# Turning the next batch's normalised input by 32-column blocks and a DRAM round trip instead of TensorE transposes

**Trace summary.** The page is one execution under the profiler, slowest core; times in us unless marked ns, Lnnn a source line. Parts: engine busy times, 40 slices in busy tenths (PEclk is TensorE's granted clock), DMA queues, the critical chain, the costliest instruction groups (busy, mean ns, idle before and its releaser), DMA issues. The chain is left out here.

```text
span 1636.4 us, 30592 instructions
## 1 busy us (share of the span) xinstructions
PE 1562.9 (96%) x9464; PEld 1374.0 (84%) x9464; DVE 1129.8 (69%) x2996; ACT 906.6 (55%) x1905; POOL 1005.4 (61%) x979
## 2 busy tenths in 40 slices
PE   7899999999999999999999999999999699999997
PEld 5788998899888988988898899889988577777776
DVE  5577676767775766676567666766767477777776
ACT  4665565665665566656565665655666344444442
POOL 3887777678676767776677677767767322222220
PEclk9999999999999999999999999999999899999999
DMA  6544545444444544454445445544454401111101
GB/s 244 168 154 142 180 147 163 142 146 151 145 135 135 164 136 137 148 163 133 147 142 155 129 145 156 158 130 146 149 164 129 126 16 38 38 38 38 38 26 39
DMA packets 170135, 207.94 MB, mean 127 GB/s; under 512 B 12023, under 2 KB 167678, under 8 KB 169726
## 3 DMA queue, kind: packets, MB, share of 16 engines
q1 hardware_dynamic: 169982, 206.12, 40.2%
HBM read 113.80 MB, written 92.27 MB: 126 GB/s over the span
## 5 line engine op out<-in xcount | busy, mean ns | idle before, releaser
L326 POOL TENSOR_SCALAR probs<-probs,inv_sum 128x512 f32<-128x512 f32 (+3 forms) x512 | 264.5, 539 | 309.1 <-DVE inv_sum L554 309.1
L403 ACT ACTIVATE probs<-probs,neg_max 128x512 f32<-128x512 f32 (+3 forms) x512 | 282.0, 552 | 258.8 <-DVE neg_max L547 258.2
L313 POOL TENSOR_TENSOR pt_lo<-pt_lo,pt_hi 128x1280 fp32r<-128x1280 f32 x128 | 378.4, 2956 | 19.5 <-ACT pt_hi L378 19.0
L523 DVE STREAM_TRANSPOSE blocks<-probs 128x384 f32<-128x384 f32 (+2 forms) x640 | 235.8, 414 | 2.5 <-POOL probs L326 2.3
L547 DVE CUSTOM_DVE_ANT_0 probs<-psum,mask 128x512 f32<-128x512 f32 (+3 forms) x512 | 222.4, 485 | 18.6 <-PE psum L600 15.6
L378 ACT ACTIVATE pt_hi<-pt_lo 128x1280 fp32r<-128x1280 f32 x128 | 163.0, 1274 | 123.5 <-DMA pt_lo<-p_dram 123.1
L600 PE MATMUL psum<-ht_hi,ws_hi 128*128 128x512 f32 x512 | 202.8, 396 | 0.0
L600 PE MATMUL psum<-kt_hi,qt_hi 128*128 128x512 f32 (+3 forms) x512 | 173.7, 339 | 30.3 <-DVE v_lo L573 16.7
L600 PE MATMUL psum<-ht_lo,ws_hi 128*128 128x512 f32 x512 | 202.3, 395 | 0.0
L600 PE MATMUL psum<-ht_hi,ws_lo 128*128 128x512 f32 x512 | 202.1, 395 | 0.0
L529 DVE TENSOR_TENSOR z_lo<-psum,z_hi 128x512 fp32r<-128x512 f32 x128 | 87.6, 684 | 138.4 <-ACT z_hi L384 138.4
(11 more groups left out here) (151 smaller groups left out, 4000.3 us busy)
## 6 DMA issues: line engine op xcount, KB each, us to landing
p_dram<-blocks SPq DMA_DIRECT2D x128, 640.0 KB, 3.1
pt_lo<-p_dram SPq DMA_DIRECT2D x512, 160.0 KB, 3.0
xin<-in_x SPq DMA_DIRECT2D x8, 512.0 KB, 4.5
xres<-in_x SPq DMA_DIRECT2D x8, 512.0 KB, 4.9
x_dram<-y SPq DMA_DIRECT2D x8, 512.0 KB, 4.1
xin<-x_dram SPq DMA_DIRECT2D x8, 512.0 KB, 3.9
xres<-x_dram SPq DMA_DIRECT2D x8, 512.0 KB, 4.3
wqk<-in_wqk SPq DMA_DIRECT2D x1, 3584.0 KB, 18.2
```

Source lines behind the costliest of these rows:

```text
L313: pool.tensor_tensor(flat[1], flat[1].bitcast(F32), flat[0], ALU.subtract).then_inc(pt_split, 1)
L326: pool.tensor_scalar(row, row, inv_sum[:, t:t + 1], 1.0, ALU.mult, ALU.mult).then_inc(p_norm, 1)
L403: act.activation(row, row, ACT.Exp, bias=neg_max[:, t:t + 1], scale=-1.0, accum_out=row_sum[:, t:t + 1]).then_inc(p_exp, 1)
L523: dve.transpose(blocks[:, :, first:first + 3 * (count - 1) + 1:3, :].rearrange("p c j q -> p j c q"), probs[:, at:at + count * P].rearrang ...
```

**Old kernel.**

| what | value |
|---|---|
| median of three executions | 1641.2 us |
| the profiled execution, and its span | 1638.11 us, 1636.4 us |
| mean granted TensorE clock | 0.987 of full speed |
| TensorE (PE) busy | 1562.9 us, 96% of the span |
| VectorE (DVE), GpSimd (POOL), ScalarE (ACT) busy | 69%, 61%, 55% |
| PE idle before L600, ended by `v_lo` of L573 (DVE) | 16.7 us in 18 waits, longest 2.0 us |
| PE transposes of `xin` in the attention layer (L609) | 72, 10.2 us busy, mean 289 ns |
| DVE centring of `xin` (L464), 128x256 | 36, 30.4 us busy, mean 905 ns (399 to 2518 ns) |
| DVE rests of `ht` (L471), 128x512 | 17, 28.6 us busy, mean 1718 ns |
| DVE block transposes of the probabilities (L523) | 640, mean 414 ns |
| SyncE store `p_dram<-blocks`, 640 KB | 3.1 us from issue to landing |
| SyncE load `pt_lo<-p_dram`, 4 x 160 KB | 3.0 us from issue to landing |
| SyncE load `xin<-in_x`, 512 KB | 4.5 us from issue to landing |

**Task.**

```python
# x: (8, 512, 256) f32; 16 heads of 128; 6 routed experts and 2 shared ones
h = layernorm(x) * (1 + ca) + sa          # ca, sa: one row of 256 per batch
q, k, v = einsum('bsd,hed->bhse', h, W_Q), ... W_K, ... W_V
pattern = softmax(causal(q @ k.T / sqrt(128)))
x = x + ga * einsum('bhse,hde->bsd', pattern @ v, W_O)
h = layernorm(x) * (1 + cb) + sb
x = x + gb * (routed_experts(h) + shared_experts(h))
```

**Patch.** The transposes on TensorE and the evacuations from PSUM by ScalarE go, and with them the wait of the scores in step 9. VectorE centres the four row tiles in steps 5 to 7 (one, two, one) and turns each by 32x32 blocks into `y` in steps 6 to 8. SyncE stores `y` to DRAM in step 8, waits for the landing, and loads it back in four transfers to `xin`, with the blocks in their places. ScalarE scales and shifts from `xin` in step 10 and makes the high part in step 11; VectorE makes the two rests in steps 11 and 12, one in each. The first batch of the kernel is still turned by TensorE.

```diff
@@ attention_layer
-    XIN_AT, MEASURE_AT, CENTER_AT, TURN_AT, SPLIT_AT = 1, 4, 6, 8, 10
+    XIN_AT, MEASURE_AT, TURN_AT, MODULATE_AT, SPLIT_AT = 1, 4, 8, 10, 11
+    CENTER_TILES = {5: (0,), 6: (1, 2), 7: (3,)}
+    TURN_TILES = {6: (0,), 7: (1, 2), 8: (3,)}
+    REST_CHUNK = {SPLIT_AT: 0, SPLIT_AT + 1: 1}
@@ SyncE step
                 if h == XIN_AT:
-                    sp.wait_ge(ln_psum, b * DC + DC)
+                    sp.wait_ge(ht32_ready, b * DC + DC)
...
+                if h == TURN_AT:
+                    sp.wait_ge(x_turned, b * NT + NT)
+                    sp.dma_start(t_dram, y[:].rearrange("p t d -> p (t d)")).then_inc(x_turned_stored, DMA_INC)
+                    sp.wait_ge(x_turned_stored, b * DMA_INC + DMA_INC)
+                    quads = t_dram.rearrange("(q i) (c g n) -> g i c q n", i=Q, c=DC, g=QUADS)
+                    for g in range(QUADS):
+                        sp.dma_start(xin[g * Q:(g + 1) * Q].rearrange("p t d -> p (t d)")
+                                     .rearrange("p (c q n) -> p c q n", c=DC, q=QUADS), quads[g])\
+                          .then_inc(x_turned_loaded, DMA_INC)
@@ ScalarE
+            def ht_modulate(b, shift, at):
+
+                act.wait_ge(x_turned_loaded, b * (QUADS * DMA_INC))
+                turned = xin[:].rearrange("p t d -> p (t d)").rearrange("p (c q t j) -> p c t q j", c=DC, q=QUADS, t=NT)
+                for c in range(DC):
+                    act.activation(ht32[:, c, :].rearrange("p (t q j) -> p t q j", t=NT, q=QUADS), turned[:, c],
+                                   ACT.Identity, bias=mod_t[:, shift + c, at], scale=mod_t[:, shift + DC + c, at])\
+                       .then_inc(ht32_ready, 1)
@@ ScalarE step, between the queries' and keys' evacuation and round_turned
+                if h == MODULATE_AT:
+                    if last:
+                        act.wait_ge(mod_ready, 2)
+                        ht_modulate(b + 1, 2 * DC, slice(0, 1))
+                    else:
+                        ht_modulate(b + 1, 0, bass.ds(b + 1, 1))
...
-                if h == TURN_AT:
-                    if last:
-                        act.wait_ge(mod_ready, 2)
-                        ht_evacuate(b + 1, V_BANK, 2 * DC, slice(0, 1))
-                    else:
-                        ht_evacuate(b + 1, V_BANK, 0, bass.ds(b + 1, 1))
@@ VectorE
-            def layer_norm_apply(b):
+            def layer_norm_apply(b, tiles=range(NT)):
 
                 dve.wait_ge(ln_rstd, b + 1)
-                for t in range(NT):
+                for t in tiles:
                     last = dve.tensor_scalar(xin[:, t, :], xin[:, t, :], mv[:, t, 0:1], rstd[:, t:t + 1],
                                              ALU.subtract, ALU.mult)
-                last.then_inc(ln_ready, 1)
+                    last.then_inc(x_centred, 1)
+
+            def turn_input(b, t):
+
+                alone(dve, x_centred, b * NT + t + 1)
+                turned = y[:].rearrange("p t d -> p (t d)").rearrange("p (r t j) -> p r t j", t=NT, j=Q)
+                dve.transpose(turned[:, :, t, :], xin[:, t, :].rearrange("p (r j) -> p r j", j=Q)).then_inc(x_turned, 1)
@@ gate_output
                 dve.wait_ge(o_done, done)
+                dve.wait_ge(x_turned_stored, b * DMA_INC + DMA_INC)
@@ VectorE step, between the turning of the probabilities and z_lo
+                if h in CENTER_TILES:
+                    layer_norm_apply(b + 1, CENTER_TILES[h])
+                if h in TURN_TILES:
+                    if h == TURN_AT - 2:
+                        dve.wait_ge(y_free, b * DMA_INC + DMA_INC)
+                    for t in TURN_TILES[h]:
+                        turn_input(b + 1, t)
+                if h in REST_CHUNK:
+                    ht_rest(b + 1, 1 - n, REST_CHUNK[h])
...
-                if h == CENTER_AT:
-                    layer_norm_apply(b + 1)
-                if h == SPLIT_AT:
-                    for c in range(DC):
-                        ht_rest(b + 1, 1 - n, c)
@@ TensorE
-                        if h == TURN_AT + 1:
-                            pe.wait_ge(ht32_ready, b * DC + DC + (1 if t == 2 else 2))
...
-                if h == TURN_AT:
-                    pe.wait_ge(s_masked, i * NT + NT)
-                    layer_norm_transposes(b + 1, V_BANK)
```

More of the change, by code:

```diff
@@ L70, in rows, with attention_layer @@
     return dram[b].rearrange("(t p) d -> p t d", p=P)
-def attention_layer(nc, shared, x, wqk_d, wv_d, wo_d, c_d, wmod_d, up_d, small, x1, p_dram):
+def attention_layer(nc, shared, x, wqk_d, wv_d, wo_d, c_d, wmod_d, up_d, small, x1, p_dram, t_dram):
     psum, stage, mod_t, gates, ident, xin, ht32, hts, xres, y, up_loaded, small_loaded, y_free = shared
@@ L164, in attention_layer @@
         ln_ready = sem("ln_ready")
+        x_centred = sem("x_centred")
+        x_turned = sem("x_turned")
+        x_turned_stored = sem("x_turned_stored")
+        x_turned_loaded = sem("x_turned_loaded")
         ln_psum = sem("ln_psum")
@@ L493, in shift_and_scale @@
                 return dve.tensor_scalar(mod_t[:, at + DC:at + 2 * DC, :], src[:, DC:, :], 1.0, None, ALU.add)
+            dve.wait_ge(x_centred, NT)
+            dve.sem_inc(ln_ready, 1)
             dve.wait_ge(mod_psum, 1)
@@ L715, in step @@
                         queries_keys(i + 1, 1 - n)
-                elif True:
+                else:
                     queries_keys(i + 1, n)
@@ L1232, in adaln_block @@
     p_dram = nc.dram_tensor("p_dram", [2, QUADS, P, (SEQ // P) * (SEQ // P + 1) // 2 * Q], F32).ap()
+    t_dram = nc.dram_tensor("t_dram", [P, (SEQ // P) * D], F32).ap()
     NT = SEQ // P
@@ L1264, in adaln_block @@
                  (b_out[0:NE, :], bdown_d), (b_out[NE:NE + 1, :], bsdown_d))
-        attention_layer(nc, shared, x, wqk_d, wv_d, wo_d, c_d, wmod_d, up_d, loads, x1, p_dram)
+        attention_layer(nc, shared, x, wqk_d, wv_d, wo_d, c_d, wmod_d, up_d, loads, x1, p_dram, t_dram)
         feed_forward_layer(nc, shared, (wg, bg, b_gate, b_up, b_sup, b_out), x1, down_d, out)
```

**Forecast.** TensorE, busy for 96% of the span, was taken to set the pace; 1.3 + 1.3 - 0.2 = 2.4 us a batch, 19 us over eight, gave 1641 - 19 = 1622 us, 8 times in 10 between 1611 and 1636 us.

**Effect.** Run time went up by 1.0%.

The changed kernel takes 1654.7 us in the median (1653.35 to 1656.17 us, four executions) where the one before takes 1641.0 us: ratio 1.0101, 95% interval 1.0074 to 1.0127. By the medians it is slower by 14 us, by the ratio by 17 us; 19 us less were forecast. The profiled execution has a span of 1653.6 us.

The account below looks back on a forecast made before the run.

Parts of the forecast that it names:

- The transposes and the wait behind them: Step 8's eight TensorE transposes (0.8 us) and the next scores' wait for ScalarE (some 0.5 us) go: 1.3 us a batch.
- The bursts cut in pieces: VectorE's centring and rests, in pieces of at most 1.7 us, fit its idle time; TensorE waits less, 1.3 us a batch.
- the 1.40 us in front of z_lo: VectorE's time before z_lo, taken as idle time that a piece of the split bursts could fill.
- the two waits for the values' rests: TensorE's waits at 580.34 and 620.64 us, about 0.9 us each: one counted gone, the other halved, 1.3 us a batch.
- The turns: Four block transposes on VectorE beside the centring, about 0.4 us each, from the 414 ns of the probabilities' ones.
- The round trip through DRAM: 512 KB on SyncE's queue, 3 to 4 us each way, step 9's store about 2 us later; TensorE loses 0.2 us a batch.
- the strongest way to a slower kernel: Store and loads delay step 9's probabilities, TensorE loses 4 us or more a batch, about 1652 us; slower by over 0.5%: 0.08.

**Why the prediction was wrong.**

**The main cause.** TensorE waits for VectorE's rests of the values in even steps, and VectorE, which had only 1.6 to 1.9 us of idle time in each of steps 5, 7 and 11 and none of it in front of z_lo, where the pieces went, was given more to do in steps 5 to 8 and relieved of nothing. TensorE's idle time for these rests went from 16.7 to 40.6 us. The larger part of what was added isn't work (the four turns are 1.7 us a batch) but waiting, 3.3 us a batch: a centring instruction that meets a running GpSimd instruction ends only after it, 0.15 us behind its end in 31 cases out of 31. Split over three steps and put where GpSimd begins its two long subtractions, the same four instructions took 6.6 us a batch in place of 3.3 us. With the same pieces in the same places, done by an instruction form that doesn't wait (0.50 us a tile), the kernel took 1642.2 us in place of 1654.7, and its ratio to the kernel before was 1.0006 in place of 1.0101: the whole loss. The pieces did it together with the rest of the change. With the pieces alone and TensorE's transposes kept, the ratio was 1.0013; with the turn and the round trip alone and the centring and the rests each in one burst, 1.0062. TensorE's wait in step 8 is 0.8 us before (1.0 to 1.2 in some batches), 1.3 with the pieces, 1.8 with the turns, 2.3 with both: the two add up, each by 0.5 to 1.0 us a batch.

**The transposes and the wait behind them, 1.3 us a batch: right.** They held TensorE 0.8 us, and the wait for ScalarE's evacuation is gone: by the distance from one step's scores to the next, in the mean of batches 1 to 7, step 9 loses 0.68 us before and nothing after. That is 1.5 us.

**The bursts cut in pieces, 1.3 us a batch gained: this is the step that failed.** The prediction read the 3.34 us that the centring of four tiles took in one row as an amount of work that can be divided, so that a piece would be at most 1.7 us and fit where VectorE idled, such as the 1.40 us in front of z_lo (the rest of the weighted values). Neither holds. The 1.40 us are of step 9, where no piece was put; in steps 5, 7 and 11, where pieces were, VectorE had no idle time in front of z_lo in any of batches 1 to 7. And the row holds four instructions of 0.4 us and one wait for GpSimd: the first took 2.38 us. The two rests in one row of 3.38 us were the same, 2.78 us for the first and 0.68 us for the second. Divided in three, the centring holds three meetings with GpSimd, and where two tiles stood together the second met the next GpSimd instruction: 1.2 + 4.2 + 1.2 us. The mean of 905 ns and the range of 399 to 2518 ns of one and the same instruction said that this was waiting. Of the two waits for the values' rests that were counted as gone and halved, one came new (step 6, 1.5 us lost a batch), one (step 8) grew from 1.9 with the transposes to 3.4 us without them, and one (step 12) from 1.0 to 1.35 us. So these waits, with what follows them, cost TensorE 4.1 us a batch more, where 1.3 us less were forecast, and the sum, forecast at 2.4 us a batch less, is 2.65 us more.

The Trainium skill, SBUF — State Buffer, "Who interferes with whom", says that VectorE and GpSimd share a pair of ports as an exclusive lock, held for the whole instruction: a `tensor_scalar` in the two-port mode takes it and one that also writes its accumulator doesn't, and a `tensor_tensor` with both inputs in SBUF contends with GpSimd's reads. The traces agree: centring 1.2 to 4.2 us for one or two tiles beside GpSimd's instructions, 0.50 us in the accumulating form, and the turns with their one input never over 0.43 us in the changed kernel. It works the other way too. In the changed kernel's timelines the rest of step 11, a `tensor_tensor` that sits out the end of GpSimd's ws_lo itself (1.61 us, where 0.68 is its time alone), starts ahead of GpSimd's pt_lo, and pt_lo, 2.96 us elsewhere, takes longer, as it does behind all 16 of these rests (3.37 to 3.46 us):

```profile
629.75 1.61 DVE L502 TENSOR_TENSOR ht_lo<-ht,ht_hi 128x512 fp32r<-128x512 f32 x1
...
630.78 3.38 POOL L329 TENSOR_TENSOR pt_lo<-pt_lo,pt_hi 128x1280 fp32r<-128x1280 f32 x1
```

**The turns, 0.4 us each: the size was right, the place wrong.** They take 416 ns, but two of them stand in step 7 in front of the values' rests, with the last centring piece, and VectorE has no idle time there. With the centring put back as a burst and the turns kept, the wait in step 8 was 1.79 us where the kernel before had 0.81, and 0.73 of the 0.98 us are those two turns.

**The clock, not in the prediction.** The wait in step 8 was 2.3 us in all of batches 1 to 7; in three of them TensorE then ran at the lower clock, granted 0.50, for 3.4 us (in one for 6.8 us), and step 8 lost 4.0 us (5.4 us) in place of 2.5. No such drop followed the waits of 0.8 to 1.2 us in step 8 before.

**The round trip through DRAM, 0.2 us a batch: right that it costs nothing on TensorE, and it was no danger.** SyncE's queue in steps 8 and 9 of the changed kernel, and ScalarE behind it (timelines):

```profile
604.68 0.34 SPq L265 DMA_DIRECT2D t_dram<-y  x1
608.77 2.56 SPq L269 DMA_DIRECT2D xin<-t_dram  x4
611.53 0.45 SPq L250 DMA_DIRECT2D p_dram<-blocks  x1
...
620.96 1.28 ACT L403 ACTIVATE pt_hi<-pt_lo 128x1280 fp32r<-128x1280 f32 x1 [2.76 <-DMA pt_lo<-p_dram]
```

The queue is held for 6.8 us, the store of step 9 goes out some 3.3 us later in its step than without the round trip (the prediction had said about 2), and ScalarE waits 2.76 us for the probabilities in step 10. TensorE, which needs them in the step after, loses 0.00 to 0.03 us in steps 9 to 11. The prediction had named this delay as the strongest way to a slower kernel, with 1652 us; that the measured 1654.7 us is near it is chance, for with the store and the four loads left out (ScalarE reads the turned blocks from `y`, their places wrong) the kernel took 1680.4 us, 26 us longer than with them. With the delay GpSimd's pt_lo begins behind the rest of step 11; without it the rest begins inside pt_lo (2.60 us in place of 1.61), and step 12 loses 3.7 in place of 1.35 us, with a fall of the clock in five of seven batches in it. Over eight batches that is 19 of the 26 us.

**What stays open.** Why the pieces alone cost 1.0 us a batch by the trace, 8 us in all, but only 2 us by the measured times (interval to 5 us) isn't settled; one profiled execution stands against several timed ones. In the kernels that turn on VectorE, step 6 loses 0.3 to 0.4 us a batch even where no centring stands in step 5 (nothing in the kernel before); VectorE stands still up to 0.47 us ahead of the first masking of step 5, and the profile names no releaser. That waiting instructions cost the whole loss is shown by an instruction form of 0.50 us a tile; a centring in places where GpSimd is idle wasn't tried. Nor was it measured what pieces in even steps alone would cost, where VectorE has 1.1 to 2.5 us of idle time in front of z_lo.

**What to carry to other kernels.**

Before a long row of an engine is cut in pieces, look at the shortest, median and longest time of its instruction: where they differ by a factor of six, the row holds waits for another engine, and pieces multiply the waits instead of dividing them. Lay the two engines' timelines side by side, and put such instructions where the other is idle, or look for a form that doesn't wait for it and gives the same values; the one tried here did not. Work moved off a busy engine gains nothing where the engine that receives it is the one that the busy one waits for; count its idle time in each step and in the very place where the new work will stand, and not over the span or in another step.

**What the runs showed of the hardware that was not expected.**

TensorE's clock fell to the lower level after waits that are short beside the span, but not after each: in the changed kernel after 2.32 to 2.33 us of standing in step 8 in three batches of seven, and not after 2.32 to 2.35 us in the other four. With the turn alone it fell in step 8 after waits of 1.77 to 1.79 us in five batches of seven (step 8 lost 3.5 to 3.6 us), and not after one of 1.68 us nor after one of 0.82 us for kt_lo with one of 1.79 us for v_lo behind it (1.8 and 2.0 us lost). So the length of the wait doesn't decide it alone. A fall of 3.4 us costs 1.6 us, nearly as much as the shorter of these waits.

A kernel with a transfer that holds up a queue by 6.8 us was faster than the one without it, here by 26 us. In the traces the transfer shifts VectorE and GpSimd, which wait for each other's instructions, against each other: the rest of step 11 took 1.61 us with it and 2.60 us without.
